# A recurrence and a scan on eight cores: more repeated columns per weight pair, and softplus's log remainder on other engines

### Which function is being tuned?

```python
def step(h, xz):                       # block 1, 196 steps, one after the other
    h_zrn = h @ Wh.T + bh
    x_z, x_r, x_n = jnp.split(xz, 3, axis=-1)
    h_z, h_r, h_n = jnp.split(h_zrn, 3, axis=-1)
    z = jax.nn.sigmoid(x_z + h_z)
    r = jax.nn.sigmoid(x_r + h_r)
    ncand = jnp.tanh(x_n + r * h_n)
    h_new = (1.0 - z) * ncand + z * h
    return (h_new, h_new)
...
dts = jnp.einsum('bkrl,kdr->bkdl', dts, dt_projs_w)          # block 2
dts = jax.nn.softplus(dts + dt_projs_b[None, :, :, None])
As = -jnp.exp(A_logs).reshape(K, DI, N)
...
    dA = jnp.exp(d_t[..., None] * As)
    h = h * dA + (d_t * u_t)[..., None] * B_t[:, :, None, :]
    y = jnp.einsum('bkcn,bkn->bkc', h, C_t)
```

### What does the change do?

Two parts. The repeats grow from 6 to 9 copies for the low parts and the last gate tile (24 to 36 columns) and from 3 to 4 for the high parts (24 to 32 columns), with the places in the PSUM bank moved to fit. In rounds 1 to 7 log_parts moves from VectorE (after group 7) to GpSimd (after drive 10), as two subtractions; the subtraction of 1 is a third ScalarE operation after the logarithm. Round 0's log_parts stays on VectorE, in the same two-subtraction form.

```diff
-SUM_AT = 448
-Z_LAST_AT = 52
-COPY_PITCH = 64
-LOW_COPIES, HIGH_COPIES = 6, 3
+SUM_AT = 432
+Z_LAST_AT = 36
+COPY_PITCH = 48
+LOW_COPIES, HIGH_COPIES = 9, 4
...
+            def log_parts(P):
+
+                pool.wait_ge(s["soft_step"], P * 4 + 4)
+                pool.tensor_tensor(soft, lnp, soft, ALU.subtract).then_inc(s["rest_ready"], 1)
+                pool.wait_ge(s["rest_ready"], P + 1)
+                pool.tensor_tensor(lnp, log_rounded, soft, ALU.subtract).then_inc(s["log_ready"], 1)
...
+                        if g == 10:
+                            log_parts(P1)
                         if g == 11:
                             for n in (2, 3):
                                 delta_step(n, P1, k1, n1 % 2, xc[i + (st + 1) // K4], head and st == 0)
...
-            def log_parts(P):
-
-                dve.wait_ge(s["soft_step"], P * 3 + 2)
-                dve.scalar_tensor_tensor(soft, lnp, -1.0, soft, ALU.add, ALU.subtract).then_inc(s["rest_ready"], 1)
-                dve.wait_ge(s["rest_ready"], P + 1)
-                dve.wait_ge(s["soft_step"], P * 3 + 3)
-                dve.tensor_tensor(lnp, log_rounded, soft, ALU.subtract).then_inc(s["log_ready"], 1)
-
-            log_parts(0)
+            dve.wait_ge(s["soft_step"], 4)
+            dve.tensor_tensor(soft, lnp, soft, ALU.subtract).then_inc(s["rest_ready"], 1)
+            dve.wait_ge(s["rest_ready"], 1)
+            dve.tensor_tensor(lnp, log_rounded, soft, ALU.subtract).then_inc(s["log_ready"], 1)
...
-                        if g == 7 and not (last and st == K4 - 1):
-                            log_parts(i * K4 + st + 1)
...
             def logarithm(P):
 
-                act.wait_ge(s["soft_step"], P * 3 + 2)
+                act.wait_ge(s["soft_step"], P * 4 + 2)
                 act.activation(log_rounded, lnp, ACT.Ln).then_inc(s["soft_step"], 1)
+                act.activation(lnp, lnp, ACT.Copy, bias=-1.0).then_inc(s["soft_step"], 1)
```

More of the change, by code:

```diff
@@ L1042, in rounded @@
             def rounded(P):
-                act.wait_ge(s["soft_step"], P * 3 + 1)
+                act.wait_ge(s["soft_step"], P * 4 + 1)
                 act.activation(lnp, soft, ACT.Copy, bias=1.0).then_inc(s["soft_step"], 1)
             def logarithm(P):
-                act.wait_ge(s["soft_step"], P * 3 + 2)
+                act.wait_ge(s["soft_step"], P * 4 + 2)
                 act.activation(log_rounded, lnp, ACT.Ln).then_inc(s["soft_step"], 1)
+                act.activation(lnp, lnp, ACT.Copy, bias=-1.0).then_inc(s["soft_step"], 1)
             def decays(P, st, g, hf, H, early=False):
```

### What did one profiled run look like?

How to read it: one execution, slowest core, us unless ns; L and a number is a source line. 1 busy time by engine, 2 the same in 40 slices (tenths; PEclk the granted TensorE clock), 3 DMA queues, 4 the chain that set the end, 5 groups by cost and what they waited for, 6 DMA issues and landing times.

```text
span 850.3 us, 31766 instructions; the slowest of 8 cores (843.7 to 850.3 us)
## 1 busy us (share of the span) xinstructions
PE 687.9 (81%) x13480; PEld 564.2 (66%) x13480; DVE 566.5 (67%) x1695; ACT 401.9 (47%) x1651; POOL 350.3 (41%) x594
## 2 busy tenths in 40 slices
PE   0789888888888888888899986777777779887687
PEld 0678777777777777777777785535455456564456
DVE  5755444444444444444446544799999999999992
ACT  2433444444444444444433331575676767666562
POOL 2675511211211211211211110198687686775740
PEclk9987999999999999999989956989999999999999
DMA  8100000000000000000000000375443445443200
GB/s 261 58 3 3 3 4 3 4 5 3 4 3 3 4 4 4 4 4 3 4 4 3 4 3 1 143 240 155 142 154 97 156 142 151 155 124 133 51 29 28
DMA packets 8306, 48.91 MB, mean 58 GB/s; under 512 B 2052, under 2 KB 3556, under 8 KB 5092
## 3 DMA queue, kind: packets, MB, share of 16 engines
q1 hardware_dynamic: 7268, 46.56, 17.8%
q10 hardware_dynamic: 896, 0.33, 0.2%
HBM read 45.27 MB, written 1.61 MB: 55 GB/s over the span
## 4 chain that ended last, share of the span: by engine, by line
PE 39%; DVE 26%; ACT 16%; issue 14%; POOL 3%; DMA 2%; DVEq 0%; SPq 0%; POOLq 0%; ACTq 0%
PE ps L1247 14%; PE ps L1255 11%; DVE arena L836 9%; DVE arena L833 8%; DVE ps L664 6%; PE ps L1266 5%; ACT h_terms L936 4%; ACT h_factors L941 3%; POOL arena L514 2%; ACT h_factors L938 2%; ACT ps L922 2%; PE ps L1289 2%; ACT ps L920 2%; DMA arena<-wh 2%; PE ps L1229 1%
## 5 line engine op out<-in xcount | busy, mean ns | idle before, releaser
L1247 PE MATMUL ps<-h_parts,wh_parts 128*128 128x24 f16 x4704 | 221.1, 186 | 0.8 <-DVE h_parts L703 0.8
L1255 PE MATMUL ps<-h_parts,wh_parts 128*128 128x24 f16 (+1 forms) x4704 | 195.6, 177 | 0.0
L460 POOL TENSOR_SCALAR h_terms<-h_terms 128x12 f32<-128x12 f32 x196 | 49.6, 253 | 348.9 <-DVE h_terms L705 348.9
L1247 PEld LDWEIGHTS ps<-h_parts,wh_parts 128*128 128x128 f16 x4704 | 165.7, 98 | 1.3 <-DVE h_parts L703 1.1
L1255 PEld LDWEIGHTS ps<-h_parts,wh_parts 128*128 128x128 f16 x4704 | 162.8, 97 | 0.0
L1407 PE MATMUL ps<-arena,ident 128*128 128x196 f32 (+1 forms) x512 | 149.0, 425 | 0.6 <-DVE arena L845 0.6
L664 DVE TENSOR_TENSOR_SCAN ps<-rz_factors,ps 128x36 f32<-128x36 f32 (+1 forms) x392 | 86.4, 220 | 91.5 <-PE ps L1255 90.9
L933 ACT ACTIVATE n_factors<-ps 128x12 f32<-128x12 f32 x196 | 37.9, 193 | 216.2 <-DVE ps L664 216.2
L1065 ACT ACTIVATE ps<-arena,abias,a 128x390 f32<-128x390 f32 x128 | 86.7, 680 | 50.5 <-DVE arena L836 27.0
L1407 PEld LDWEIGHTS ps<-arena,ident 128*128 128x128 f32 x512 | 87.2, 194 | 19.5 <-issue 1.5
L703 DVE TENSOR_TENSOR_SCAN h_parts<-h_factors,h_terms 128x36 f16<-128x36 f32 x196 | 47.2, 241 | 78.9 <-ACT h_factors L941 78.9
(11 more groups left out here) (213 smaller groups left out, 1106.1 us busy)
## 6 DMA issues: line engine op xcount, KB each, us to landing
wx_sb<-b_by_state SPq DMA_DIRECT2D x8, 1568.0 KB, 7.5
wh_parts<-b_by_state SPq DMA_DIRECT2D x8, 1568.0 KB, 6.3
arena<-b_by_image SPq DMA_DIRECT2D x16, 784.0 KB, 9.2
wx_sb<-wx SPq DMA_DIRECT2D x3, 576.0 KB, 15.5
arena<-wh SPq DMA_DIRECT2D x3, 576.0 KB, 13.9
x_sb<-x_seq SPq DMA_DIRECT2D x3, 392.0 KB, 6.1
out<-xhat SPq DMA_DIRECT2D x1, 588.0 KB, 3.4
out<-xhat SPq DMA_DIRECT2D x3, 196.0 KB, 1.9
```

What stands on the lines that cost most here:

```text
L1247: pe.matmul(copies(t, gate, m, LOW_COPIES)[:, :, :, S_HIGH], wh_parts[:, 1, gate, k, m * 128:(m + 1) * 128], h_parts[:, k * B:(k + 1) * B, ...
L1255: mm = pe.matmul(copies(t, gate, m, n)[:, :, :, S_LOW:S_HIGH + 1], wh_parts[:, 0, gate, k, m * 128:(m + 1) * 128], h_parts[:, k * B:(k + 1 ...
```

### How fast was the old version?

| | before |
|---|---|
| time, median of 3 (lowest to highest) | 850.54 us (850.14 to 850.64) |
| the profiled execution's own time | 852.09 us |
| span of its slowest core, core 3 (all cores) | 850.3 us (843.7 to 850.3) |
| mean granted TensorE clock of core 3 (all cores) | 0.952 (0.952 to 0.964) |
| VectorE busy from 600 to 830 us | 227.09 us |
| GpSimd, ScalarE, TensorE busy from 600 to 830 us | 161.81, 152.61, 179.37 us |
| mean of one weight load L1255, of one matmul L1397 | 97 ns, 253 ns |
| start of two h_parts scans L703 in turn, one step apart | 299.77, 302.13 us |
| ScalarE's operation on 588 columns (L1045, L1050) | 0.68 to 0.70 us |

### What was expected?

VectorE was taken to pace the scan stage, and TensorE's load-and-matmul pairs, with the clock, the recurrence. From 850.5 us, 10 for the log operations and 4 for the clock were subtracted: 836.5 us, between 829 and 843.

### Did it help?

The kernel now needs 1.1% more time.

The kernel after takes 861.2 us (median of 4 runs, 860.62 to 861.9), against 850.59 us before: the ratio is 1.011, with a 95% interval of 1.0075 to 1.0145 (it is taken over the runs; the quotient of the two medians is 1.0125). The change made the kernel slower, by about 1%.

What follows compares the result with a forecast made beforehand.

Steps and rivals of the forecast that it cites:

- 36 columns are 16 ns and should hide behind the 24 ns of the load: Recurrence, TensorE: the widened matmuls stay hidden behind the weight load, so a step at full clock stays at 2.36 us.
- The price of 0.44 ns a column: Recurrence, TensorE: cost per matmul column, taken from a 196-column matmul at 87 ns with its load hidden.
- The way to the slower side: Recurrence: columns not hidden add 0.095 us x 196 = 19 us, giving 859 us; chance of slower 0.06.
- 4 us back from lapses: Recurrence after the input projections run out: wider matmuls keep TensorE busier, so the clock gives back 4 us.
- 7 us if it held everywhere: Recurrence: if the clock holds in all these stretches, about 60 us of lapses at 0.3 us a step, 7 us return.
- -10 us: Scan stage: net change from moving the log operations off VectorE, round 0's delay included.
- 11 us from seven rounds: Scan stage: seven rounds each lose 2 x 0.80 us of VectorE's log operations, 11 us.
- 0.7 us lost in round 0: Round 0: its log operations stay on VectorE but wait for the logarithm and the new copy, 0.7 us later.

### Why was the prediction wrong?

**Main cause.** The repeats of the low parts (the state times the low halves of the weights) grew from 24 to 36 columns, each written to a single word with a gap of two or three words to the next. Their matmuls then followed each other every 31 ns instead of 25, and a step of the recurrence took 2.49 to 2.50 us instead of 2.36, about 26 us over 195 steps. Two runs show it: with the old number of repeats in the new places the step was 2.36 us and the kernel took 841.05 us instead of 861.2 us; with 36 columns kept for the low parts and 32 for the high parts (the high halves of the weights, written in pairs of neighbouring words), but the low parts written side by side, a pair took 25 ns, the step was 2.36 us as well and the kernel took 837.95 us (this kernel's low products land in wrong places; columns and instructions are the same). Against the 26 us stood 8 us that the clock gave back and about 9 us from the moved log operations, so the whole change cost about 1%.

**The step that failed: "36 columns are 16 ns and should hide behind the 24 ns of the load".** The price of 0.44 ns a column came from a matmul that writes 196 neighbouring words. The low parts write single words, and those took 31 ns for 36, 0.86 ns each, close to two cycles at 2.4 GHz, instead of 16 ns. In a kernel with 28 of them a pair still took 25 ns. That it is the weight load which sets these 24 to 25 ns is the prediction's reading; no run tried it. The Trainium skill (PSUM — Partial Sum Buffer, Specifications (TRN2)) says that cachelines of PSUM are 8 bytes and that "any non-contiguous AP slows matmuls significantly". The traces agree where the columns are many (31 ns scattered against 25 ns side by side, both with 36); with 24 or 28 scattered columns at full clock, 25 ns a pair, nothing of it was seen.

**The trace before had the price.** In a stretch of the kernel before at a granted clock of 0.50 (1.2 GHz), its timeline shows (L1273 is the last gate tile, which writes runs of four neighbouring words, L1247 the low parts):

```profile
492.75 0.33 PEld L1273 LDWEIGHTS ps<-h_parts,wh_parts 128*128 128x128 f16 x9
493.00 0.50 PEld L1289 LDWEIGHTS ps<-arena,wp_sb 128*128 128x128 f32 x2
...
493.86 0.53 PEld L1247 LDWEIGHTS ps<-h_parts,wh_parts 128*128 128x128 f16 x12
...
494.32 0.37 PEld L1255 LDWEIGHTS ps<-h_parts,wh_parts 128*128 128x128 f16 x9
```

By start times, nine loads of the last gate tile (side by side) take 0.25 us, 28 ns each, and twelve of the low parts (single words) 0.46 us, 38 ns each, with 24 columns in both. So at half clock the scattered columns stood out, and 38 ns is 1.6 ns a column, nearly two cycles of 0.83 ns. Read so, 36 columns at full clock are 29 to 30 ns, an estimate from this row; 31 ns were measured.

**The way to the slower side.** The prediction named one, columns that are not hidden, with 859 us and a chance of 6%. That the time came close to it is luck, as the sum behind it is not what happened. It charged 0.44 ns for each further column, 5.3 ns on 12 low and 3.5 ns on 9 high matmuls, 0.095 us a step and 19 us in all. Measured were 6 and 2 ns; the r gate's scan came 0.06 us later, the n gate's another 0.05 us, from 18 matmuls that the sum left out, and the step grew by 0.13 to 0.14 us, 26 us in all. It also left out what the clock gives back, 8 us.

**The clock.** Forecast: 4 us back from lapses (stretches at a granted clock below 1.00), 7 us if it held everywhere. In the kernel after it held through nearly all of the recurrence: the cores' mean clock over the whole kernel rose from 0.952-0.964 to 0.982-0.984, and the part of the recurrence above full-clock steps fell from 9.2 to 1.2 us. The direction was right and the size too small by half. The forecast counted only the lapses after the input projections have run out, and those cost the kernel before 5.3 us (36 steps from 420.00 to 510.22 us, at 2.36 us each 84.96 us); another 4.3 us lay in the first 17 steps (40.82 to 85.20 us), where the granted clock was 0.79 from 45 to 85 us (busy time of VectorE's h_parts scans, their count, granted clock, DMA share, GB/s):

```profile
45.00:85.00 40.00, 5.10 (x15) 0.79 0.01 3
```

The full 8.0 us came only with the slowed step. With the low parts written side by side, so with the same columns but the quick step, the clock was 0.961 to 0.973, and the recurrence took 463.92 us, 3.7 us above full-clock steps, where the kernel with the old repeats stood 7.7 us above them: 4.0 us back, on the slowest core of one execution each. With 28 and 24 columns the clock was 0.969 to 0.978. It held most fully where the step was slowed (also with 64 columns for the high parts, 0.981 to 0.987); whether the longer step itself is the reason was not tried.

**The log operations.** Forecast: -10 us, of which 11 us from seven rounds and 0.7 us lost in round 0. The mechanism held: the rounds and the end together took 285.96 us instead of 295.98 us, 10.0 us of the 11, GpSimd's addition of relu, which had waited 23.0 us for VectorE over the seven rounds, waited no more, and the kernel with this part and the old repeats took 0.9884 of the time before. Round 0 lost 1.3 us rather than 0.7 us, so the part gave 8.7 us and not 10. The 1.3 us are the stretch from ScalarE's last silu (L985 before, at 545.68 us; L987 after, at 563.21 us) to round 0's first scan, 8.64 us before and 9.93 us after. VectorE's first subtraction had run beside the logarithm, and now waits for it and for the copy behind it, as the timeline after shows:

```profile
567.24 0.68 ACT L1053 ACTIVATE arena<-arena 128x588 f32<-128x588 f32 x1
567.95 0.77 DVE L811 TENSOR_TENSOR arena<-arena 128x588 f32<-128x588 f32 x1 [1.21 <-ACT arena L1053]
```

### What carries over to other kernels?

Price a matmul's columns by a row with the same writing pattern. Here single scattered words cost about twice what neighbours cost (0.86 against 0.44 ns a column), and that showed only where it was longer than the 25 ns that a pair took anyway. If a trace has a stretch at half clock, compare its rows there: what hides behind another cost at full clock may stand out, as the 24 scattered columns did here (38 ns against 28 ns side by side). And take a change with two parts as two predictions; here 10 us of gain in the scan rounds stood against 18 us of loss in the recurrence, and the old repeats with the moved log operations take 841 us.

### What was not expected of the hardware?

- 36 columns into single words took 31 ns a matmul, 36 in runs of four neighbours 25 ns, 64 in pairs 41 ns (a pair every three words) or 35 ns (every four).
- The high parts, in pairs with 32 columns, took 26 ns beside scattered low parts and 24 ns beside low parts written side by side. The reason is open.
- The cores' mean granted clock was 0.982-0.984 with a step of 2.49 us, and 0.961-0.973 with the same number of columns in a step of 2.36 us.
